# A recommendation tower in fp32 on one core: 50 full steps per slice, a third looked-up group, transposes on VectorE and layers in 32-column tiles

## The chip, the core and the metric

The kernel runs on one core of a Trainium2 chip. The metric is device time in microseconds (us) of one launch, lower is better. Engines are called as in the profile: PE is TensorE (matmuls), PEld its weight loads, DVE is VectorE, ACT is ScalarE, POOL is GpSimd, SP is SyncE.

## What is computed

For 2048 samples, 40 embedding rows of 32 numbers are looked up (tables of 1,000 to 125,000 rows). Every pair of the 40 fields gives one number, and three dense layers follow. Cut to that:

```python
e = jnp.stack([tbl_0[ids[:, 0]], ..., tbl_39[ids[:, 39]]], axis=1)      # 2048 x 40 x 32
z = jnp.einsum('bke,kef,bkf->bk', e[:, I], W, e[:, J])                  # 780 pairs i<j, W: 780 x 32 x 32
h = jnp.concatenate([z, dense_ctx], axis=1)                             # 796 columns
h = jnp.maximum(h @ W_top1 + b_top1, 0.0)                               # 512
h = jnp.maximum(h @ W_top2 + b_top2, 0.0)                               # 256
y = h @ W_top3                                                          # 1
```

## The kernel before

**Tiling.** The batch is cut into 4 slices of 512 samples. The 40 fields form 10 groups of 4, so a group's embeddings are one tile of 128 partitions (4 fields by 32) by 512 samples, kept in `eT` (14 slots). A step is a pair of groups (g, s) with s up to g: 55 steps per slice, in the order of g. For s < g, `make_units` multiplies each of the four fields of s (32 rows) with a 32x128 block of weights, four matmuls side by side in the array (L409), into four PSUM banks, two "units" of two banks each. DVE multiplies each unit with the tile of g (`multiply`, L267). `reduce` (L434) then sums over the 32 rows of each field with a 128x32 selector, one matmul per bank, side by side in four column tiles of `zbank`. A step with s = g has the six pairs inside a group and is one unit: two 64-row matmuls (L415), one multiply, two reduces. After each 8 steps ACT copies `zbank` into `zs` (L333), one of 7 input tiles of the first layer. In the last step of a slice four small matmuls add the 16 dense inputs (L429). All of it is fp32, and each fp32 matmul is two instructions in the trace. PSUM has eight banks: `ring` with three units (6 banks), `zbank`, and `misc`.

**Groups 0 and 1** are looked up without a gather: DVE builds a one-hot tile from the ids (`build_hot`, L253), 8 chunks per group, and PE multiplies it with the table split into three bf16 parts (`look_up`, L384, 12 matmuls per chunk in 32-column tiles) into `misc`. The table is split at the start by ACT and DVE.

**Groups 2 to 9** are gathered by POOL, 16 indirect DMAs per group and slice (L230, 128 rows each), samples on partitions. PE turns them with four 128x128 transposes into `misc` (`turn`, L393), and ACT copies the result into `eT` (L306). POOL goes on to the same group of the next slice when that has been turned.

**Layers.** The three layers of slice s run during slice s+1: 38 products per slice (4 x 7, 2 x 4 and 2), each one 128x128 matmul (L446; 128x1 for the last layer) into `misc`, which ACT takes. The last slice's layers run at the end, with 6 of the products moved before it.

**Order.** Everything is laid out by hand. The PE program of a step is: `make_units` of step j, then whatever the tables `TURN_AT`, `MLP_AT` and `LOOK_AT` put at j, then `reduce` of step j-1. `make_units` waits once for both of its units:

```python
                free = u + UNITS[j] - RING
                if free > 0:
                    pe.wait_ge(multiplied, free)
```

DVE goes through the multiplies in the same order, with the hot tiles built two steps ahead of their use. SP issues the loads, at the start the broadcast ids (`idb`), then the weights; for each later slice `idb` again.

Of the kernel before, what the change touches and what calls it, by code (L numbers as in the profile page):

```python
# [7 lines left out]
P = 128  # L8
B = 2048
F = 40  # L10
D = 32
NS = 4
N = B // NS
NT = N // P
GS = P // D
NG = F // GS
HG = 2
GG = NG - HG
PV = 125
# [3 lines left out]
STEPS = [(g, s) for g in range(NG) for s in range(g + 1)]  # L23
ROW = [g * (g + 1) // 2 for g in range(NG + 1)]
NJ = len(STEPS)
KT = (NJ + SPT - 1) // SPT
UNITS = [2 if g != s else 1 for g, s in STEPS]
UOFF = [sum(UNITS[:j]) for j in range(NJ + 1)]
NU = UOFF[-1]
LAST = NJ - 1  # L30

# [22 lines left out]
FIRST_TURN_AT = {2: 2, 3: 5, 4: 9, 5: 14, 6: 20, 7: 27, 8: 35, 9: 44}  # L54
FIRST_LOOK_AT = [(10, 14), (15, 20)]
TAIL_AT = LAST - KT + 2


def turn_at(s, j):
    table = TURN_AT if s else FIRST_TURN_AT  # L60
    return next((g for g in table if table[g] == j), None)
# [11 lines left out]
def look_at(s, j, kts):  # L73
    if s == NS - 1:
        return []
    return [(g, k) for g in range(HG) for k in spread((LOOK_AT if s else FIRST_LOOK_AT)[g], kts[g], j)]

# [8 lines left out]

def misc_order(kts):

    uses = [("e", 0, g) for g in range(HG)]
    for s in range(NS):  # L90
        for j in range(NJ):
            g = turn_at(s, j)
            if g is not None:
                uses.append(("e", s, g))
            uses += [("mlp", s - 1, t) for t, k in mlp_at(s, j) if k == MLP_K[t] - 1]
            uses += [("e", s + 1, g) for g, k in look_at(s, j, kts) if k == kts[g] - 1]
    return {use: n for n, use in enumerate(uses)}


def filled(place, use):  # L100

    return sum(n <= place[use] and not (what == "e" and i < HG) for (what, _, i), n in place.items())


def build(nc, vocab, ids_oh, ids_g, ctxT, w_pairs, w1, w2, vecs, consts, tables, scratch, out):
    kts = [vocab[g * GS] // PV for g in range(HG)]
    KTM = max(kts)
    HOTS = sum(kts)
    assert all(v == kts[i // GS] * PV for i, v in enumerate(vocab[:HG * GS]))
    place = misc_order(kts)  # L110

    with ExitStack() as ctx:
# [10 lines left out]
        wres = sb("wres", [P, NJ, P], F32)  # L123
        eT = sb("eT", [P, ES, N], F32)
        enat = sb("enat", [P, GG, NT, P], F32)
        idx = sb("idx", [P, GG, NS, NT, GS], I32)
        idraw = sb("idraw", [P, HG * GS * B // P], I32)
        idhalf = sb("idhalf", [P, HG * GS * B // P], F16)
        idb = sb("idb", [P, HG, GS, N], F16)
        hot = sb("hot", [P, OR, GS, N], BF16)  # L130
        tsplit = [sb(f"tsplit{g}", [P, 3, GS, kts[g], D], BF16) for g in range(HG)]
        prod = sb("prod", [P, PQ, 4, N], F32)
        zs = sb("zs", [P, ZS, N], F32)
        w1s = sb("w1s", [P, KT, H1], F32)
# [4 lines left out]
        dense = sb("dense", [DENSE, NS, N], F32)  # L139
# [4 lines left out]
        def half_of_prod(g, half):  # L144
            flat = prod[:].rearrange("p q a n -> p (q a n)")[0:PV]
# [18 lines left out]
        idhalf_out = sem("idhalf_out")  # L164
        con_in = sem("con_in")
# [423 lines left out]
```

## Time and profile before

| | us |
|---|---|
| median of 3 runs | 747.66 (745.9 to 747.95) |
| the profiled execution, own time | 745.44 |
| its span in the trace | 743.6 |
| first multiply starts | 36.0 |
| slices 0 to 3 begin at | 36.0, 198.5, 372.8, 542.6 |
| last multiply ends | 709.3 |

A slice is taken to begin with its first multiply on DVE. PE is busy 91% of the span, POOL's queue of gathers 67% with 0.3 us between two of them, DVE 70%. The busy share of PE is an average over stages that wait for different things, so the stages are read apart below. In the timeline, a row is a run of equal instructions: its start, how long it lasted until its last end, and in brackets how long the engine had been idle and for whom. Matmuls overlap, so what a group costs is the distance to the start of the next group, not its length.

### The profile page before, as it was taken

The numbers are of one execution on the slowest core, as the hardware profiler recorded it, in microseconds if no ns is written. First come the engines' busy times: TensorE is split into PE (matmuls) and PEld (weight loads), VectorE is DVE, ScalarE is ACT, GpSimd is POOL, SyncE is SP. The second block draws the span as 40 slices with busy tenths as digits, with TensorE's granted clock in tenths as the row PEclk, the third lists the DMA queues.
The fourth block names the chain that finished last, engine by engine and source line by source line (L and its number), as shares of the span: only waits on it lengthen the run. The fifth ranks groups of instructions, "written<-read, shape, count | busy, mean of one in ns | idle before, by whom it ended". The sixth has DMA issues, their size and how long they took to land.

```text
span 743.6 us, 10396 instructions
## 1 busy us (share of the span) xinstructions
PE 676.1 (91%) x4432; PEld 187.3 (25%) x4432; DVE 519.1 (70%) x469; ACT 64.9 (9%) x101; POOL 497.3 (67%) x516
## 2 busy tenths in 40 slices
PE   0794888888999899999999999999999999999998
PEld 0321222112222222222222222222222222222233
DVE  2783888888765566799966667799975566678810
ACT  2100000000001101100001001100011011010011
POOL 6777777777777777777777777777777777720000
PEclk9996999999999999999999999999999999999999
DMA  6930020000000000000300000000000000000000
GB/s 168 341 52 14 14 71 14 14 14 14 15 15 13 14 14 14 13 14 14 69 15 14 13 14 15 14 13 13 13 15 13 15 14 14 13 5 1 1 1 0
DMA packets 25189, 20.93 MB, mean 28 GB/s; under 512 B 10044, under 2 KB 23972, under 8 KB 25000
## 3 DMA queue, kind: packets, MB, share of 16 engines
q0 software_dynamic: 16384, 8.42, 6.6%
q1 hardware_dynamic: 6560, 10.56, 4.8%
q10 hardware_dynamic: 2200, 1.30, 0.6%
q8 instruction: 35, 0.57, 0.3%
q14 instruction: 10, 0.08, 0.0%
HBM read 20.20 MB, written 0.04 MB: 27 GB/s over the span
## 4 chain that ended last, share of the span: by engine, by line
PE 56%; POOL 25%; issue 9%; DVE 9%; DMA 1%; ACT 0%; DVEq 0%
POOL enat L230 25%; PE ring L409 16%; PE zbank L434 15%; PE misc L446 14%; DVE prod L267 8%; PE ring L446 4%; PE ring L415 4%; PE misc L393 2%; PE misc L384 1%; PE zbank L429 0%; DVE hot L253 0%; DMA enat<-table,idx 0%; DMA idx<-ids_g 0%; ACT h L313 0%; ACT zs L333 0%
## 5 line engine op out<-in xcount | busy, mean ns | idle before, releaser
L230 POOL DMA_INDIRECT enat<-table,idx x512 | 497.1, 971 | 158.4 <-issue 155.4
L267 DVE TENSOR_TENSOR prod<-ring,eT 128x1024 f32<-128x1024 f32 x400 | 472.0, 1219 | 158.2 <-PE ring L409 136.7
L434 PE MATMUL zbank<-prod,con 128*32 128x512 f32 x1600 | 235.9, 604 | 1.3 <-DVE prod L267 0.7
L409 PE MATMUL ring<-eT,wres 32*128 32x512 f32 x1440 | 206.2, 642 | 22.5 <-DVE prod L267 22.3
L409 PEld LDWEIGHTS ring<-eT,wres 32*128 32x128 f32 x1440 | 56.4, 183 | 178.9 <-DVE prod L267 162.2
L446 PE MATMUL misc<-zs,w1s 128*128 128x512 f32 x182 | 95.2, 629 | 0.7 <-ACT zs L333 0.7
L384 PE MATMUL misc<-hot,tsplit 125*32 125x512 bf16 x768 | 51.5, 395 | 22.4 <-DVE hot L253 21.7
L434 PEld LDWEIGHTS zbank<-prod,con 128*32 128x32 f32 x1600 | 38.4, 108 | 129.0 <-DVE prod L267 59.7
L253 DVE TENSOR_SCALAR hot<-idb,con 125x2048 bf16<-125x2048 f16 x64 | 47.9, 771 | 16.4 <-PE misc L384 16.3
L415 PE MATMUL ring<-eT,wres 64*128 64x512 f32 x160 | 45.2, 641 | 0.0
L446 PEld LDWEIGHTS misc<-zs,w1s 128*128 128x128 f32 x182 | 29.3, 188 | 62.3 <-issue 60.7
L306 ACT ACTIVATE eT<-misc 128x512 f32<-128x512 f32 x40 | 23.9, 598 | 197.6 <-PE misc L393 117.0
L333 ACT ACTIVATE zs<-zbank 128x512 f32<-128x512 f32 x28 | 16.7, 597 | 271.5 <-PE zbank L434 271.5
L393 PE MATMUL misc<-con,enat 128*128 128x128 f32 x128 | 21.3, 290 | 17.6 <-DMA enat<-table,idx 17.5
L384 PEld LDWEIGHTS misc<-hot,tsplit 125*32 125x32 bf16 x768 | 17.4, 98 | 67.6 <-issue 55.5
L446 PE MATMUL misc<-h,w2s 128*128 128x512 f32 x48 | 25.4, 631 | 0.0
L393 PEld LDWEIGHTS misc<-con,enat 128*128 128x128 f32 x128 | 13.7, 143 | 42.2 <-issue 42.2
L415 PEld LDWEIGHTS ring<-eT,wres 64*128 64x128 f32 x160 | 12.0, 184 | 33.1 <-issue 10.5
L310 ACT ACTIVATE h<-misc,vec 128x512 f32<-128x512 f32 x13 | 9.0, 689 | 127.7 <-PE misc L446 127.7
L446 PE MATMUL ring<-zs,w1s 128*128 128x512 f32 x42 | 18.2, 592 | 0.0
L446 PEld LDWEIGHTS misc<-h,w2s 128*128 128x128 f32 x48 | 7.6, 188 | 16.5 <-issue 16.5
L446 PEld LDWEIGHTS ring<-zs,w1s 128*128 128x128 f32 x42 | 8.0, 190 | 10.0 <-issue 10.0
(23 smaller groups left out, 44.5 us busy)
## 6 DMA issues: line engine op xcount, KB each, us to landing
enat<-table,idx POOLq DMA_INDIRECT x512, 2.3
idb<-scratch SPq DMA_DIRECT2D x8, 512.0 KB, 6.2
w1s<-w SPq DMA_DIRECT2D x1, 1792.0 KB
prod<-table ACTq DMA_DIRECT2D x8, 125.0 KB
wres<-w_pairs SPq DMA_DIRECT2D x1, 640.0 KB, 12.2
wres<-w_pairs SPq DMA_DIRECT2D x1, 576.0 KB, 10.7
wres<-w_pairs SPq DMA_DIRECT2D x1, 512.0 KB, 9.2
w2s<-w SPq DMA_DIRECT2D x1, 512.0 KB, 17.1
```

The source lines that it names most:

```text
L230: pool.indirect_dma_start(out=enat[:, g - HG, t, f * D:(f + 1) * D], out_offset=None, in_=tables[g * GS + f], in_offset=bass.IndirectOffse ...
L253: nc.vector.tensor_scalar(hot[0:PV, n % OR], idb[0:PV, g], vcol[g][0:PV, k:k + 1], None, ALU.is_equal).then_inc(hot_ready, 1)
L267: nc.vector.tensor_tensor(prod[:, step % PQ, 2 * h:2 * h + 2], ring[:, u % RING], e_g, ALU.mult).then_inc(multiplied, 1)
L306: nc.scalar.activation(eT[:, e_slot(s, g)], misc[:], ACT.Copy).then_inc(misc_taken, 1)
L310: return nc.scalar.activation(h1[:, t], src, ACT.Relu, bias=b1c[:, t:t + 1])
L333: nc.scalar.activation(zs[:, (s * KT + k) % ZS], zbank[:], ACT.Copy).then_inc(z_taken, 1)
L384: mm = nc.tensor.matmul(misc[f * D:(f + 1) * D], tsplit[g][0:PV, part, f, k], hot[0:PV, n % OR, f], start=(k == 0 and part == 0), stop=(k ...
L393: mm = nc.tensor.transpose(misc[:, t * P:(t + 1) * P], enat[:, g - HG, t], ident)
L409: mm = nc.tensor.matmul(ring[:, (u + a // 2) % RING, a % 2], wres[a * D:(a + 1) * D, j], e_s[a * D:(a + 1) * D], start=True, stop=True)
L415: mm = nc.tensor.matmul(ring[:, u % RING, i], wres[i * 2 * D:(i + 1) * 2 * D, j], e_s[i * 2 * D:(i + 1) * 2 * D], start=True, stop=True)
L434: mm = nc.tensor.matmul(zbank[a * D:(a + 1) * D], pick, prod[:, step % PQ, a], start=fresh, stop=last, skip_group_check=True)
L446: return nc.tensor.matmul(dst, w, x, start=(k == 0), stop=(k == MLP_K[t] - 1))
```

## The change

- **Steps.** The one-unit steps (g, g) are joined in twos: for odd g one step (g, g) holds the inner pairs of g-1 and g. A slice has 50 steps, all of two units, four banks, two multiplies and four reduces; 100 multiplies per slice, as before.
- **Waits.** `make_units` waits for the ring before each unit, not once for both.
- **Look-ups.** Fields are sorted by table size, and three groups are looked up for slices 0 to 2, two for slice 3 (`HOT`): 88 chunks where there were 64, over 128 rows (tables padded). POOL gathers 464 times where there were 512.
- **Gathers** come out as 32-sample blocks, four fields on the partitions of four 32-row blocks, from one joined table per group; DVE adds the field's first row to the indices at the start. DVE transposes each gathered group by 32x32 blocks right into `eT` (29 times, 128x512), ahead of the group's first multiply. PE's transposes and ACT's copies of them are gone.
- **Layers.** Each 128x128 product is issued as four 128x32 ones. The products now stand in steps 1 to 31, without gaps.
- **Dense inputs** are loaded into 4 rows of each 32-row block of the seventh input tile (`zlast`), so L429's matmuls are gone, and ACT copies that tile in four pieces.
- **Last slice.** 12 products of first-layer tiles 1 to 3 run in steps 33 to 44 and are kept with their bias in `h1`; 5 of tile 0 in steps 45 to 49, one after. At the end DVE adds the rest and takes the maximum with 0. The second layer goes over its inputs in the order in which they come.
- **Start.** Tables are one DMA per group, loaded with the first weights on ACT's queue; DVE splits table g+1 between the hot tiles.

```diff
+HOT = [3, 3, 3, 2]
-STEPS = [(g, s) for g in range(NG) for s in range(g + 1)]
+STEPS = [(g, s) for g in range(1, NG) for s in range(g + g % 2)]
+STEPS = [(g, s) if s < g else (g, g) for g, s in STEPS]
-TURN_AT = {2: 1, 3: 4, 4: 9, 5: 14, 6: 20, 7: 27, 8: 35, 9: 44}
-MLP_AT = [(5, 9), (10, 14), (15, 20), (21, 27), (28, 31), (31, 34), (34, 35)]
-LOOK_AT = [(36, 44), (45, 55)]
-FIRST_LOOK_AT = [(10, 14), (15, 20)]
+MLP_AT = [(1, 7), (7, 13), (13, 19), (19, 25), (25, 28), (28, 31), (31, 32)]
+FIRST_LOOK_AT = {2: [(8, 12), (19, 24)], 3: [(8, 12), (13, 18), (19, 24)]}
+LOOK_AT = {2: [(32, 41), (41, 50)], 3: [(32, 38), (38, 44), (44, 50)]}
+PART_AT = {1: (33, 37), 2: (37, 41), 3: (41, 45)}
+HELD_AT, HELD_K = (45, 50), 5
...
+            def turn_group(s, g):
+                dve.wait_ge(gathered[g - G0], 16 * NB * sum(g >= h for h in HOT[:s + 1]))
+                wait_slot(dve, s, g)
+                nc.vector.transpose(eT[:, e_slot(s, g)], enat[:, g - G0]).then_inc(e_turned, 1)
 
             def multiply(s, j):
...
-                    dve.wait_ge(misc_taken, place["e", s, g] + 1)
+                    if g >= HOT[s]:
+                        turn_group(s, g)
+                    wait_group(dve, s, g)
...
-            def turn(s, g):
-                wait_misc(("e", s, g))
-                pe.wait_ge(gathered[g - HG], (s + 1) * 16 * NT * GS)
-                for t in range(NT):
-                    mm = nc.tensor.transpose(misc[:, t * P:(t + 1) * P], enat[:, g - HG, t], ident)
-                mm.then_inc(misc_full, 1)
...
-                free = u + UNITS[j] - RING
-                if free > 0:
-                    pe.wait_ge(multiplied, free)
+                for h in range(2):
+                    u = s * NU + 2 * j + h
+                    if u >= RING:
+                        pe.wait_ge(multiplied, u - RING + 1)
...
-                return nc.tensor.matmul(dst, w, x, start=(k == 0), stop=(k == MLP_K[t] - 1))
+                rows = w.shape[1]
+                for c in range(0, rows, D):
+                    e = min(c + D, rows)
+                    mm = nc.tensor.matmul(dst[c:e], w[:, c:e], x, start=(k == first), stop=(k == MLP_K[t] - 1),
+                                          skip_group_check=True)
+                return mm
...
+            pe.wait_ge(z_taken, s * KT + KT - 1)
+            mlp_product(s, 0, KT - 2, misc[:])
+            reduce(s, LAST)
+            for t in range(1, H1 // P):
+                for k in range(PART_K, KT - 1):
+                    mlp_product(s, t, k, tail_bank(t), first=PART_K)
+            pe.wait_ge(z_taken, s * KT + KT)
+            for t in range(H1 // P):
+                mlp_product(s, t, KT - 1, tail_bank(t)).then_inc(tail_full, 1)
```

The PE program early in slice 1, where the layers of slice 0 run; before (L409 and L415 are the units, L446 the layers, L393 a group's transposes, L434 the reduces):

```order
L434 MATMUL zbank<-prod,con 32x512 x4
L409 MATMUL ring<-eT,wres 128x512 x4
L446 MATMUL misc<-zs,w1s 128x512
L434 MATMUL zbank<-prod,con 32x512 x4
L415 MATMUL ring<-eT,wres 128x512 x2
L393 MATMUL misc<-con,enat 128x128 x4
L434 MATMUL zbank<-prod,con 32x512 x4
```

The same stretch of PE now (L473 the units, L500 the layers, L484 the reduces):

```order
L484 MATMUL zbank<-prod,con 32x512 x4
L473 MATMUL ring<-eT,wres 128x512 x4
L500 MATMUL misc<-zs,w1s 32x512 x8
L484 MATMUL zbank<-prod,con 32x512 x4
L473 MATMUL ring<-eT,wres 128x512 x4
L500 MATMUL misc<-zs,w1s 32x512 x4
L484 MATMUL zbank<-prod,con 32x512 x4
```

Layer products have the reduces' shape now, stand right ahead of them, and no transposes stand between.

DVE in slice 0, behind the looked-up groups' hot tiles; before:

```order
L267 TENSOR_TENSOR prod<-ring,eT 128x1024 x2
L253 TENSOR_SCALAR hot<-idb,con 125x2048 x2
L267 TENSOR_TENSOR prod<-ring,eT 128x1024 x2
L253 TENSOR_SCALAR hot<-idb,con 125x2048
L267 TENSOR_TENSOR prod<-ring,eT 128x1024 x132
```

DVE at the same place now:

```order
L300 TENSOR_SCALAR hot<-idb,con 128x2048
L321 TENSOR_TENSOR prod<-ring,eT 128x1024 x6
L306 STREAM_TRANSPOSE eT<-enat 128x512
L321 TENSOR_TENSOR prod<-ring,eT 128x1024 x16
L306 STREAM_TRANSPOSE eT<-enat 128x512
```

Each gathered group's transpose stands ahead of its first multiply, and DVE waits there for the gather.

## Rows read from the trace of the kernel before

**Rows 1.** The page, part 4: the chain that ended last, by engine.

```profile
PE 56%; POOL 25%; issue 9%; DVE 9%; DMA 1%; ACT 0%; DVEq 0%
```

**Rows 2.** Windows by slice, then the tail: length, busy per engine, PEclk, DMA share, GB/s.

```profile
36.00:198.50 162.50, 134.47 (x1024) 34.56 (x1027) 128.50 (x117) 9.56 (x16) 123.20 (x130) 0.96 0.13 26
198.50:372.80 174.30, 167.55 (x1112) 46.12 (x1108) 128.11 (x117) 14.88 (x24) 132.85 (x137) 1.00 0.10 20
372.80:542.60 169.80, 167.42 (x1112) 46.11 (x1108) 127.93 (x116) 14.88 (x24) 129.58 (x133) 1.00 0.08 14
542.60:709.30 166.70, 162.46 (x920) 42.43 (x916) 118.15 (x100) 13.68 (x22) 85.88 (x91) 1.00 0.06 10
709.30:743.60 34.30, 30.62 (x84) 11.86 (x76) 0.04 (x1) 5.31 (x8) 0.00 (x0) 1.00 0.00 1
```

**Rows 3.** Windows: slice 2 up to the last step with no hot tiles.

```profile
372.80:490.10 117.30, 116.87 (x632) 31.77 (x628) 77.76 (x68) 11.89 (x19) 88.96 (x94) 1.00 0.08 14
```

**Rows 4.** Timeline of PE, a step with one layer product, slice 1.

```profile
306.17 1.14 PE L409 MATMUL ring<-eT,wres 32*128 32x512 f32 x8
307.24 1.12 PE L446 MATMUL misc<-h,w2s 128*128 128x512 f32 x2
308.30 1.06 PE L434 MATMUL zbank<-prod,con 128*32 128x512 f32 x8
309.29 1.14 PE L409 MATMUL ring<-eT,wres 32*128 32x512 f32 x8
```

**Rows 5.** Timeline of PE, a step with transposes, then one with a look-up chunk.

```profile
317.21 0.66 PE L393 MATMUL misc<-con,enat 128*128 128x128 f32 x4
317.80 1.07 PE L434 MATMUL zbank<-prod,con 128*32 128x512 f32 x8
318.79 1.14 PE L409 MATMUL ring<-eT,wres 32*128 32x512 f32 x8
319.86 0.83 PE L384 MATMUL misc<-hot,tsplit 125*32 125x512 bf16 x12
320.52 1.03 PE L434 MATMUL zbank<-prod,con 128*32 128x512 f32 x4
321.48 1.14 PE L409 MATMUL ring<-eT,wres 32*128 32x512 f32 x8
```

**Rows 6.** Timeline of DVE, two steps with nothing but units and reduces, slice 0.

```profile
156.18 2.35 DVE L267 TENSOR_TENSOR prod<-ring,eT 128x1024 f32<-128x1024 f32 x2 [0.17 <-PE ring L409]
158.71 2.35 DVE L267 TENSOR_TENSOR prod<-ring,eT 128x1024 f32<-128x1024 f32 x2 [0.17 <-PE ring L409]
```

**Rows 7.** Timeline of DVE in the look-up stage of slice 2.

```profile
495.32 0.74 DVE L253 TENSOR_SCALAR hot<-idb,con 125x2048 bf16<-125x2048 f16 x1
495.98 2.34 DVE L267 TENSOR_TENSOR prod<-ring,eT 128x1024 f32<-128x1024 f32 x2
498.24 0.74 DVE L253 TENSOR_SCALAR hot<-idb,con 125x2048 bf16<-125x2048 f16 x1
```

**Rows 8.** Windows of line L230 alone (POOL busy, count): two groups each.

```profile
3.00:45.40 42.40, 32.59 (x32) 1.00 0.81 238
127.00:167.00 40.00, 30.23 (x32) 1.00 0.08 14
310.00:352.00 42.00, 32.55 (x32) 1.00 0.07 14
```

**Rows 9.** Timeline of PE: the longest wait for a gather.

```profile
67.22 1.09 PE L393 MATMUL misc<-con,enat 128*128 128x128 f32 x4 [10.66 <-DMA enat<-table,idx]
```

**Rows 10.** Timeline of the start: ACT, DVE, PE.

```profile
12.61 1.06 ACT L289 ACTIVATE tsplit<-prod 125x1024 bf16<-125x1024 f32 x1
...
20.74 3.51 DVE L253 TENSOR_SCALAR hot<-idb,con 125x2048 bf16<-125x2048 f16 x5
...
21.68 7.08 PE L384 MATMUL misc<-hot,tsplit 125*32 125x512 bf16 x96 [21.68 <-DVE hot L253]
...
29.46 5.37 PE L384 MATMUL misc<-hot,tsplit 125*32 125x512 bf16 x96 [0.70 <-ACT eT L306]
```

**Rows 11.** Timeline of PE after the last multiply.

```profile
713.68 18.19 PE L446 MATMUL ring<-zs,w1s 128*128 128x512 f32 x42
...
739.52 1.88 PE L446 MATMUL ring<-h,vec 128*1 128x512 f32 x4 [0.78 <-ACT h L313]
```

More of the change, by code:

```diff
@@ L84, in e_slot, with unit_after, last_source_use, turned @@
     return (s * NG + g) % ES
+def unit_after(s, g, src):
+    return s * NU + 2 * STEPS.index((g, src)) + 2
+def last_source_use(s, g):
+    return unit_after(s, NG - 1, g if g < NG - 2 else NG - 1)
+def turned(s, g):
+    return sum(NG - h for h in HOT[:s]) + g - HOT[s] + 1
+def loads(s, g):
+    return sum(g < h for h in HOT[:s + 1])
 def misc_order(kts):
[L89 removed]
+    uses = [("e", 0, g) for g in range(HOT[0])]
     for s in range(NS):
         for j in range(NJ):
[L92 to L94 removed]
             uses += [("mlp", s - 1, t) for t, k in mlp_at(s, j) if k == MLP_K[t] - 1]
             uses += [("e", s + 1, g) for g, k in look_at(s, j, kts) if k == kts[g] - 1]
+            uses += [("part", s, t) for t, k in part_at(s, j) if k == PART_K - 1]
     return {use: n for n, use in enumerate(uses)}
 def filled(place, use):
[L102 to L106 removed]
+    return sum(n <= place[use] and what != "e" for (what, _, _), n in place.items())
+def build(nc, kts, ids_oh, ids_g, ctxT, w_pairs, w1, w2, vecs, consts, hot_tables, tables, scratch, out):
     KTM = max(kts)
[L108 to L109 removed]
+    CH = [sum(kts[:HOT[s]]) for s in range(NS)]
     place = misc_order(kts)
+    GG = NG - G0
+    def chunk(s, g, k):
+        return sum(CH[:s]) + sum(kts[:g]) + k
     with ExitStack() as ctx:
@@ L192, in tail_bank, with wait_group, wait_slot @@
             return ring[:, (t - 1) // 2, (t - 1) % 2] if t else misc[:]
+        def wait_group(engine, s, g):
+            if g < HOT[s]:
+                engine.wait_ge(misc_taken, place["e", s, g] + 1)
+            else:
+                engine.wait_ge(e_turned, turned(s, g))
+        def wait_slot(engine, s, g):
+            was = s * NG + g - ES
+            if was >= 0:
+                before, group = divmod(was, NG)
+                engine.wait_ge(u_ready, last_source_use(before, group))
+                if group >= NG - 2:
+                    engine.wait_ge(multiplied, before * NU + NU)
         block = ctx.enter_context(nc.Block())
@@ L375, in look_up @@
             def look_up(s, g, k):
-                n = s * HOTS + sum(kts[:g]) + k
+                n = chunk(s, g, k)
                 if k == 0:
                     wait_misc(("e", s, g))
-                    if s == 0:
+                    if loads(s, g) == 1:
                         pe.wait_ge(part_lo, g + 1)
@@ L457, in _ @@
             pe.wait_ge(con_in, 16)
-            for g in range(HG):
+            for g in range(HOT[0]):
                 for k in range(kts[g]):
@@ L549, in constants, with hot_table @@
         vcol[:, g, :k] = np.arange(P)[:, None] * k + np.arange(k)
-    return np.concatenate([sel, dsel, vcol.reshape(P, -1), np.eye(P, dtype=np.float32)], axis=1)
+    first = np.cumsum([[0] + vocab[g * GS:g * GS + GS - 1] for g in range(G0, NG)], axis=1)
+    return np.concatenate([sel, vcol.reshape(P, -1), np.repeat(first.T, D, axis=0).astype(np.float32)], axis=1)
+def hot_table(tabs, k):
+    t = np.zeros((GS, P * k, D), np.float32)
+    for f, tab in enumerate(tabs):
+        t[f, :tab.shape[0]] = tab
+    return t.reshape(GS, P, k, D).transpose(1, 0, 2, 3)
 def kernel(dense_ctx, ids, W_top1, b_top1, W_top2, b_top2, W_top3, L0_rec_W, **tables):
@@ L573 @@
         "vecs": _np.concatenate([_np.asarray(x).reshape(-1, P).T for x in (b_top1, b_top2, W_top3)], axis=1),
-        "consts": constants(kts),
+        "consts": constants(kts, vocab),
     }
-    for i, f in enumerate(order):
-        arrays[f"table{i}"] = tabs[f]
+    for g in range(NH):
+        arrays[f"hot_table{g}"] = hot_table(of_group[g], kts[g])
+    for g in range(G0, NG):
+        arrays[f"table{g}"] = _np.concatenate(of_group[g])
     arrays = {k: _np.ascontiguousarray(v) for k, v in arrays.items()}
```

361 lines of the change are left out of this document (187 added, 174 removed).

## The prediction, made blind

> **What bounds the kernel now.** I read the chain of waits first: PE has 56% of it, POOL 25% [rows 1]. POOL's share is the first third of the span. PE waits there for gathers, once for 10.66 us [rows 9]: POOL needs 20.0 us per group (40.0 for two), 21 to 21.2 while loads run [rows 8], so 8 groups are 160 us, and slice 0 takes 162.5 [rows 2]. Windows by slice show what comes later: in slices 2 and 3 PE is busy 167.42 of 169.8 us and 162.46 of 166.7, DVE 128 and 118 [rows 2]. So from slice 2 on PE is the bound, but not everywhere. I read the timeline for what a group of matmuls costs, from its start to the next one's. Units 1.07, a product of a layer 1.06, four reduces 0.99 [rows 4]. A group's transposes 0.59 [rows 5]. A look-up chunk 0.66, and the reduces behind it 0.96 [rows 5]. In the tail, 42 instructions of products take 18.19, which is 0.43 each or 0.85 per product [rows 11]. So a product costs 0.20 more between units and reduces than behind another product. DVE needs 2.26 for a step's two multiplies and 0.66 for a hot tile [rows 7].
>
> From these come three kinds of step. With a product, PE needs 3.12 and DVE 2.3: PE sets it. With a chunk, PE needs 2.7 and DVE 2.92 [rows 7]: DVE sets it. With neither, PE needs 2.06 and DVE 2.3, but the step takes 2.53, with DVE idle for 0.17 and waiting for units [rows 6]: both units wait for one multiply, so multiply, units, multiply form a loop.
>
> The prices give slice 2's first 36 steps back: 28 x 2.06 + 8 x 2.05 (steps inside a group) + 26 groups of products x 1.06 + 12 more products x 0.85 + 7 x 0.59 = 116; the row says 117.3 [rows 3].
>
> **The change, part by part.**
> *Products in 32-column tiles.* Bounds for a product standing ahead of reduces: 0.85 (behind its like) and 1.06 (today's). The nearest row is the chunk, which has the new shape and stands in the same place: 12 bf16 matmuls at 0.66, against 12/4 x 0.213 = 0.64 from the streaming rate (half of 0.427), and the reduces behind it are no dearer, 0.96 [rows 5]. So I take 0.85, and 2.90 for a step with one product (1.07 + 0.85 + 0.98), 3.76 with two.
>
> *Joined inner pairs.* A (g, g) step was 1.06 + 0.99. Two of them become 1.92 + 0.99, since the four 64-row matmuls run two at a time: 1.2 less, five times a slice.
>
> *PE's transposes* leave: 8 x 0.59 per slice. DVE gets one of its own per gathered group. No row shows it. Half of a multiply's elements would be 0.6; the upper bound I take is a whole step's 2.3 [rows 7]; below nothing is excluded, as DVE had no such work. I take 0.6, as the nearest row per element. It is hidden in product steps (DVE is free for 0.6 of 2.9); it counts in the others. DVE waits for the gather in its own order, and the multiplies behind it wait too.
>
> The Trainium skill, VectorE: DVE Perf Modes, The three transpose paths, gives 311 ns for 128x128 bf16 on VectorE; four of these make 1.24 us, an estimate by that page. No run here shows it. By it the sum would be 7 us more.
>
> *Waits per unit.* The first unit may now start one multiply earlier. If the two halves run side by side though they start apart, the loop opens, and a bare step is DVE's 2.3.
>
> *Third looked-up group.* 8 chunks x 0.66 more for PE and for DVE in slices 0 to 2; POOL has 7 groups.
>
> **The sum.**
> Start: ACT is held by issuing DMAs until about 11 and splits at 12.61; the first hot tile is at 20.74, look-ups take 7.1 + 0.7 + 5.4 [rows 10]. Now there are 6 DMAs to issue, so the hot tiles wait for the ids, some 14.5 (they are issued at 8.3), then 8 hot tiles, a table's last parts 2.4, 8 more, 1.2, 8 more: the first multiply at about 37, in place of 36.
> Slice 0: DVE 50 x 2.28 + 24 x 0.66 + 7 x 0.6 + 2% for coupling = 137, so 37 + 140 = 177 with the inner-pair steps. POOL has group 9 ready at about 4 + 7 x 20.4 + 2.8 (each later load of ids costs two to three us, rows 8) + 1.3 = 153; from there 10 steps and a transpose are 24: 177.5. A tie; I take 177.5.
> Slices 1 and 2, steps 0 to 31: 2.35 + 24 x 2.90 + 7 x 3.76 + 4 x 0.85 (second inner halves) + 0.5 for step 1, which waits for the four-piece copy = 102.2. Steps 32 to 49: DVE 18 x 2.28 + 24 x 0.66 + 2 x 0.6 = 58.1, and 2% as in slice 2, where 51.6 by these prices took 52.5 (169.8 less 117.3): 59.3. Together 161.5; PE needs 54 for the second part, so it is not late there. POOL's 7 groups are 140 us plus loads, less than a slice; group 7 of slice 1 comes out even with its step, for which I add 1: 162.5 and 161.5.
> Slice 3: 102.2 + 2.9 + 12 x 2.90 + 5 x 2.90 + 0.85 = 155.3.
> Last multiply ends: 177.5 + 162.5 + 161.5 + 155.3 = 657.
> Tail: it had 32 products; now 1 + 6 + 4 + 8 + 2 = 21, the first of them and the last reduce beside the last multiplies. 6 + 4 + 8 = 18 x 0.85 = 15.4, reduces 1, relu 0.95, one last product 0.85 + 0.2, copy and store 2.2: 20.5 against 34.3 [rows 2, 11]. DVE's add and maximum, about 1.1 per tile, lie under two products, 1.7.
> Span 677; before, its own time was 1.8 above the span, and the median 2.2 above that: **about 680**, 9% less.
>
> Where it comes from: start and slice 0 -21, slices 1 to 3 -12, -8, -11, tail -14.
>
> **The rivals.**
> *The columns still pay.* If 32-column fp32 products are told apart from reduces (other operands, other weights), each of 3 x 31 + 17 = 110 groups keeps its 0.20: +22, 702. The chunk's row speaks against it.
> *Long transposes.* At 1.24, 11 of them stand in DVE-bound steps: +7, 687. At 2.3, +1.7 for each of these and 0.8 for the 15 in product steps: about +30, 710.
> *Slower: halves that don't overlap.* The four unit matmuls run together because they are issued together. With a wait between the halves they may run one after the other: 0.85 for each of 180 such steps, where PE is or becomes the bound: about +130, 810. It turns into a loss from 0.37 us a step on (67 / 180). For it: nothing in the trace has a wait inside a group. Against it: in product steps both waits have long been met. A milder form, only where the halves start apart, costs 0.3 in the 27 bare steps of slice 0: +8, 688.
> The Trainium skill, TensorE: Matmul & The Clock Gate, The mechanism, says that matmuls start and end strictly in program order. By it the milder form is what happens, 688. The row speaks of units issued together only, so it stands open [rows 4].
> *POOL again.* A gather from a joined table could take longer. At 1.5 us in place of 1.25, 464 of them are 696 us, and POOL sets the end near 745, no change. The rows are of the same 128 bytes, so I give it little.
>
> **Chances.** Forecast (670 to 686) 0.57; transposes of 1.24 us (687) 0.10; units that start apart and stretch their group (688) 0.09; columns still pay 0.08; transposes of 2.3 0.06; halves that don't overlap 0.04; POOL 0.02; faster than 670 0.04, if the start is earlier or the look-up stage less DVE-bound. The likeliest gives 680. The range, 666 to 704, has the forecast, both of the mild cases and the columns, 0.84 in all. A measurement tells 0.3% from no change, 2.2 us: faster 0.94, same 0.01, slower 0.05.
>
> **What would show it.** PE: one product, from its start to the reduces', 0.85 and not 1.06; a bare step 2.3 and not 2.53 on DVE. DVE: the transpose's length; look-up steps of 3.3. No wait of PE for a gather, and of DVE at most 2 us at a time. Slices of about 141, 162, 161 and 155, tail 20. Units starting apart whose group is much longer than 1.07, or a clock below 1.00 after a long wait, would prove it wrong.

## The result and the profile after

| | before | after |
|---|---|---|
| median (4 runs each) | 747.35 | 682.19 (680.82 to 684.08) |
| ratio | | 0.9133, interval 0.9107 to 0.9158 |
| the profiled execution, own time | 745.44 | 682.39 |
| its span | 743.6 | 680.6 |

The forecast was 680, with a range of 666 to 704. Lengths by slice are read from one profiled execution of each kernel. The page of the kernel after, parts 1, 4 and 5:

```profile
PE 649.8 (95%) x5424; PEld 181.9 (27%) x5424; DVE 556.8 (82%) x538; ACT 56.4 (8%) x86; POOL 456.7 (67%) x468
...
PE 79%; POOL 12%; issue 4%; DMA 2%; ACT 1%; DVE 1%; SPq 0%; DVEq 0%
...
L306 DVE STREAM_TRANSPOSE eT<-enat 128x512 f32<-128x512 f32 x29 | 20.3, 700 | 4.7 <-DMA enat<-table,idx 4.7
```

PE is busy 95% of the span, DVE 82%. The chain has PE at 79% where it had 56, and POOL at 12% where it had 25 [rows 1]. The transpose's row is the one that no row of before could give: 0.70 us each, and 4.7 us of idle time in front of all 29, for gathers.

Windows of the kernel after, with the columns of [rows 2]: the four slices and the tail, then slices 1 and 2 in two parts each, steps 0 to 31 (products) and 32 to 49 (look-ups), then three windows round a place in slice 0.

```profile
38.60:189.00 150.40, 143.11 (x1084) 41.16 (x1088) 136.72 (x132) 5.38 (x9) 114.45 (x119) 0.98 0.20 38
189.00:349.60 160.60, 159.92 (x1384) 45.34 (x1380) 137.44 (x132) 12.44 (x20) 122.83 (x125) 1.00 0.11 20
349.60:504.60 155.00, 154.01 (x1288) 43.03 (x1284) 131.66 (x123) 11.85 (x19) 118.43 (x121) 1.00 0.09 14
504.60:659.20 154.60, 153.92 (x1220) 39.63 (x1216) 122.53 (x108) 12.72 (x20) 74.74 (x80) 1.00 0.06 10
659.20:680.60 21.40, 19.19 (x168) 5.24 (x160) 3.17 (x6) 5.00 (x8) 0.00 (x0) 1.00 0.01 2
189.00:291.80 102.80, 102.12 (x808) 26.37 (x804) 81.59 (x74) 8.86 (x14) 78.13 (x82) 1.00 0.10 14
291.80:349.60 57.80, 57.80 (x580) 18.96 (x576) 55.85 (x58) 3.58 (x6) 44.70 (x44) 1.00 0.14 32
349.60:452.40 102.80, 102.12 (x808) 26.38 (x804) 80.96 (x73) 8.86 (x14) 77.81 (x83) 1.00 0.09 14
452.40:504.60 52.20, 51.89 (x484) 16.65 (x480) 50.70 (x50) 2.99 (x5) 40.62 (x39) 1.00 0.09 14
110.00:119.00 9.00, 9.00 (x94) 2.75 (x88) 7.14 (x7) 0.60 (x1) 6.81 (x8) 1.00 0.75 134
119.00:124.00 5.00, 1.66 (x12) 0.30 (x4) 0.93 (x2) 0.60 (x1) 3.78 (x5) 0.94 0.42 109
124.00:130.00 6.00, 4.94 (x20) 1.22 (x20) 4.41 (x4) 0.00 (x0) 4.59 (x5) 0.50 0.10 16
```

Against [rows 2], and against the sum of the prediction:

| part | before | after | difference | predicted length |
|---|---|---|---|---|
| start | 36.0 | 38.6 | +2.6 | 37 |
| slice 0 | 162.5 | 150.4 | -12.1 | 140.5 |
| slice 1 | 174.3 | 160.6 | -13.7 | 162.5 |
| slice 2 | 169.8 | 155.0 | -14.8 | 161.5 |
| slice 3 | 166.7 | 154.6 | -12.1 | 155.3 |
| tail | 34.3 | 21.4 | -12.9 | 20.5 |
| span | 743.6 | 680.6 | -63.0 | 677 |

The span is 3.6 us above the 677 of the prediction, but two parts are much farther off: slice 0 took 9.9 us more than predicted and slice 2 took 6.5 less. They nearly cancel. The experiments below are mostly about these two and about which part of the change brings what.

**A product step.** Timeline of PE and of DVE in the kernel after, slice 2:

```profile
386.70 1.14 PE L473 MATMUL ring<-eT,wres 32*128 32x512 f32 x8
387.77 1.06 PE L500 MATMUL misc<-zlast,w1s 128*32 128x512 f32 x8
388.65 1.04 PE L484 MATMUL zbank<-prod,con 128*32 128x512 f32 x8
389.62 1.14 PE L473 MATMUL ring<-eT,wres 32*128 32x512 f32 x8
...
385.02 2.36 DVE L321 TENSOR_TENSOR prod<-ring,eT 128x1024 f32<-128x1024 f32 x2 [0.57 <-PE ring L473]
387.29 0.70 DVE L306 STREAM_TRANSPOSE eT<-enat 128x512 f32<-128x512 f32 x1
388.03 2.35 DVE L321 TENSOR_TENSOR prod<-ring,eT 128x1024 f32<-128x1024 f32 x2
```

From start to start: units 1.07, a product 0.88 (388.65 - 387.77), reduces 0.97, so 2.92 for the step where [rows 4] had 3.12. DVE's idle 0.57 per step is PE's; the transpose falls into such a gap.

**The wait in slice 0.** Timeline of SP, DVE and PE in the kernel after:

```profile
110.30 1.46 SPq L249 DMA_DIRECT2D idb<-scratch  x3
...
123.04 0.71 DVE L306 STREAM_TRANSPOSE eT<-enat 128x512 f32<-128x512 f32 x1 [4.66 <-DMA enat<-table,idx]
...
119.53 1.13 PE L473 MATMUL ring<-eT,wres 32*128 32x512 f32 x4
125.06 2.08 PE L473 MATMUL ring<-eT,wres 32*128 32x512 f32 x4 [4.41 <-DVE prod L321]
127.07 1.94 PE L484 MATMUL zbank<-prod,con 128*32 128x512 f32 x8
```

SP issues the ids of slice 2's looked-up groups (three loads of 512 KB) at 110.30, 110.70 and 111.25. POOL issued the last two gathers of group 7 behind them, by 113.6, and DVE could transpose only at 123.04. In that time the DMA engines are 0.75 busy, where 0.1 is usual (windows above). PE is idle for 4.41, and in the window from 124 to 130 its granted clock is 0.50, the lower of its two levels (1.2 GHz): the reduces at 127.07 last 1.94 where they last 1.04 elsewhere.

**Steps with neither product nor look-up.** Timeline of DVE and of PE in slice 0 of the kernel after:

```profile
145.40 14.01 DVE L321 TENSOR_TENSOR prod<-ring,eT 128x1024 f32<-128x1024 f32 x12
...
148.89 1.17 PE L473 MATMUL ring<-eT,wres 32*128 32x512 f32 x8
150.07 1.06 PE L484 MATMUL zbank<-prod,con 128*32 128x512 f32 x8
151.06 1.48 PE L473 MATMUL ring<-eT,wres 32*128 32x512 f32 x8
152.55 1.07 PE L484 MATMUL zbank<-prod,con 128*32 128x512 f32 x8
```

Twelve multiplies run without a gap, 2.34 per step in place of 2.53 with its 0.17 of waiting [rows 6]. The units' groups last 1.17 and 1.48, since their halves start apart, and no wait follows.

**The start and the tail.** Timeline of POOL and DVE at the start of the kernel after, then of PE and DVE in its tail:

```profile
5.83 1.10 POOL L279 DMA_INDIRECT enat<-table,idx  x1 [5.38 <-DVE idx L330]
...
15.60 3.40 DVE L300 TENSOR_SCALAR hot<-idb,con 128x2048 bf16<-128x2048 f16 x5 [4.00 <-DMA idb<-scratch]
...
666.93 2.76 PE L500 MATMUL ring<-zlast,w1s 128*32 128x512 f32 x24
669.51 7.05 PE L500 MATMUL ring<-h,w2s 128*32 128x512 f32 x64
...
668.04 0.69 DVE L347 TENSOR_TENSOR h<-ring,h 128x512 f32<-128x512 f32 x1 [8.89 <-PE ring L500]
668.77 0.43 DVE L349 TENSOR_SCALAR h<-h 128x512 f32<-128x512 f32 x1
```

POOL starts 1.8 us later than the 4 of the prediction, and the hot tiles wait for their ids until 15.60, 1.1 later. In the tail PE goes from the first layer to the second without a wait, over DVE's add and maximum.

### The profile page after: what moved, and what is told of

It is laid out like the page before. It is cut to its first block, busy times and chain, and to the rows that moved or that the text cites. A ratio compares the mean times of both kernels' runs of the same rounds, so it can differ in the third digit from the quotient of the medians.

```text
span 680.6 us, 12355 instructions
## 1 busy us (share of the span) xinstructions
PE 649.8 (95%) x5424; PEld 181.9 (27%) x5424; DVE 556.8 (82%) x538; ACT 56.4 (8%) x86; POOL 456.7 (67%) x468
## 4 chain that ended last, share of the span: by engine, by line
PE 79%; POOL 12%; issue 4%; DMA 2%; ACT 1%; DVE 1%; SPq 0%; DVEq 0%
PE ring L473 31%; PE zbank L484 23%; PE misc L500 19%; POOL enat L279 12%; PE misc L453 4%; PE ring L500 2%; DMA enat<-table,idx 2%; ACT zlast L399 1%; DMA con<-consts 1%; DVE prod L321 1%; DVE eT L306 0%; DVE idx L330 0%; ACT yrow L372 0%; SPq L251 0%; DVE hot L300 0%
## 5 line engine op out<-in xcount | busy, mean ns | idle before, releaser
L279 POOL DMA_INDIRECT enat<-table,idx x464 | 456.5, 984 | 146.4 <-issue 141.1
L473 PE MATMUL ring<-eT,wres 32*128 32x512 f32 (+1 forms) x1600 | 272.4, 640 | 7.3 <-DVE prod L321 7.2
L484 PE MATMUL zbank<-prod,con 128*32 128x512 f32 x1600 | 212.2, 597 | 0.3
L473 PEld LDWEIGHTS ring<-eT,wres 32*128 32x128 f32 (+1 forms) x1600 | 84.0, 184 | 197.0 <-issue 106.3
L500 PE MATMUL misc<-zs,w1s 128*32 128x512 f32 x720 | 93.4, 603 | 2.0 <-ACT zlast L399 2.0
L453 PE MATMUL misc<-hot,tsplit 128*32 128x512 bf16 x1056 | 68.7, 391 | 18.9 <-DVE hot L300 18.9
L484 PEld LDWEIGHTS zbank<-prod,con 128*32 128x32 f32 x1600 | 47.4, 110 | 110.5 <-issue 74.3
L300 DVE TENSOR_SCALAR hot<-idb,con 128x2048 bf16<-128x2048 f16 x88 | 65.6, 774 | 8.6 <-PE misc L453 4.7
L453 PEld LDWEIGHTS misc<-hot,tsplit 128*32 128x32 bf16 x1056 | 23.1, 98 | 76.7 <-issue 52.8
L500 PEld LDWEIGHTS misc<-zs,w1s 128*32 128x32 f32 x720 | 15.7, 108 | 68.2 <-issue 68.2
L500 PE MATMUL misc<-h,w2s 128*32 128x512 f32 x192 | 24.3, 601 | 0.0
L306 DVE STREAM_TRANSPOSE eT<-enat 128x512 f32<-128x512 f32 x29 | 20.3, 700 | 4.7 <-DMA enat<-table,idx 4.7
L500 PE MATMUL misc<-zlast,w1s 128*32 128x512 f32 x104 | 13.8, 604 | 0.0
L500 PEld LDWEIGHTS misc<-h,w2s 128*32 128x32 f32 x192 | 4.4, 108 | 17.2 <-issue 17.2
L500 PE MATMUL ring<-h,w2s 128*32 128x512 f32 x64 | 7.0, 592 | 0.0
```

The lines of the kernel that those rows point to most:

```text
L279: pool.indirect_dma_start(out=enat[:, g - G0, b * D:(b + 1) * D], out_offset=None, in_=tables[g - G0], in_offset=bass.IndirectOffsetOnAxis ...
L300: nc.vector.tensor_scalar(hot[:, n % OR], idb[:, g], vcol[g][:, k:k + 1], None, ALU.is_equal).then_inc(hot_ready, 1)
L306: nc.vector.transpose(eT[:, e_slot(s, g)], enat[:, g - G0]).then_inc(e_turned, 1)
L453: mm = nc.tensor.matmul(misc[f * D:(f + 1) * D], tsplit[g][:, part, f, k], hot[:, n % OR, f], start=(k == 0 and part == 0), stop=(k == kts ...
L473: mm = nc.tensor.matmul(ring[:, u % RING, i], wres[rows, block], eT[rows, slot], start=True, stop=True)
L484: mm = nc.tensor.matmul(zbank[a * D:(a + 1) * D], pick, prod[:, step % PQ, a], start=(m == 0), stop=(z_tile_done(j) is not None), skip_gro ...
```

## The experiments

Medians of the kernel before on the same chips were 747.2 (the first four experiments on "after": wide products, one wait, double transposes, two groups), 748.0 (ids later, one chunk, one group less, narrow products before) and 747.17 (the last three). Lengths by slice are from each one's profiled execution; the start of an unchanged start stage came out between 37.6 and 39.1 in them, so a difference of the medians of 1.5 us or less is not read.

### The ids of slice 2 loaded later

```diff
             for s in range(1, NS):
                 sp.wait_ge(hot_ready, chunk(s, 0, 0))
+                if s == 2:
+                    sp.wait_ge(e_turned, turned(0, NG - 1))
                 load_ids_broadcast(s)
```

> The changed kernel (682.2) with the ids for slice 2's look-ups loaded only when slice 0's last group has been transposed. In the changed kernel these 1.5 MB come at 110 us and group 7's last gathers, issued by 113.6, land only at 123: DVE waits 4.7 us, PE 5.2, and the granted clock is 0.50 for the 6 us behind it. Theory, that the load delays the gather: the wait goes and the low clock with it, slice 0 takes about 144 in place of 150.4: 676. Rival, that POOL is late by itself (1.33 us per gather beside hot tiles in place of 1.25): the wait shrinks by a microsecond or two: 681.

675.01 (673.94 to 675.48), 7.2 less than the kernel after. Window of slice 0, and the timeline of DVE in its last third:

```profile
37.60:181.20 143.60, 140.36 (x1084) 40.83 (x1088) 136.66 (x131) 5.37 (x9) 109.47 (x113) 1.00 0.23 42
```

```profile
156.59 0.70 DVE L308 STREAM_TRANSPOSE eT<-enat 128x512 f32<-128x512 f32 x1
157.32 11.75 DVE L323 TENSOR_TENSOR prod<-ring,eT 128x1024 f32<-128x1024 f32 x10
```

Slice 0 is 6.8 shorter (143.6 for 150.4), the other slices are unchanged (160.5, 155.1, 154.5), no transpose waits, and the clock is 1.00 throughout. The load took the 6.8: 4.7 as a wait and some 2 by the clock behind it. It is a load that was never late itself; it was early, and in the gathers' way. The recorded rival, that POOL is late by itself, falls: here POOL issued the last gather of group 7 by 114.13, 0.5 later than in the kernel after, and yet DVE transposed the group at 117.59 without a wait.

It seems to matter which of the two goes out first, and that changes from one execution to the next. In the traces of three of the kernels below the load stands where it does in the kernel after, but its first part went out behind the start of the last gather of group 7: at 111.75 for 111.51 (wide products), 113.43 for 111.95 (one wait) and 114.06 for 112.58 (double transposes). None of the three has a wait for a gather. In the last two DVE came to the transpose only at 121.44 and 122.06, which would have hidden a late landing too; the first, at 119.74, is the better witness.

### One wait for both units, twice

```diff
+                free = s * NU + 2 * j + 2 - RING
+                if free > 0:
+                    pe.wait_ge(multiplied, free)
                 for h in range(2):
                     u = s * NU + 2 * j + h
-                    if u >= RING:
-                        pe.wait_ge(multiplied, u - RING + 1)
```

> The changed kernel with one wait for both units, as before. Theory: only bare steps feel it, 2.35 to 2.53 us on DVE. Slice 0 has some 27 of them, 5 us; look-up and product steps stay as they are, since DVE or PE is the bound there. About 687. Rival, that starting the units apart stretches their group and costs something: 682 or below. A second rival, that the look-up steps (3.2 us for DVE with 1.33 hot tiles) rest on the split wait too: 45 such steps at up to 0.2 us more, 695.

683.7, only 1.5 more than after, slices 152.0, 160.8, 155.3, 154.5. That says little: this kernel is slower ahead of the place where the kernel after waits for its gather, and that wait was gone, so the one hid the other. It also has a stretch at the lower clock of its own in slice 0 (0.51 from 81 to 84, behind 3 us in which PE was busy for 1.16). So it was made again where no gather is late, on the kernel with the later ids.

> e5 with one wait for both units. e2 made the same edit where slice 0 had 4.7 us of waiting for a gather, which can have hidden the loss. Theory: 17 bare steps behind slice 0's group 7 go from 2.35 to 2.53 us on DVE, 3 us, and the joined steps there wait once for both halves, 1 us: 679. Rival, that the split wait is worth nothing because DVE's 0.17 us of idle time per step is made good elsewhere: 675.

683.62, 8.6 more than 675.01. Slice 0 takes 150.7 for 143.6, the others 160.8, 155.3 and 154.5. Timeline of DVE, one of this kernel's steps with units and reduces alone, the rest alike:

```profile
169.02 2.35 DVE L323 TENSOR_TENSOR prod<-ring,eT 128x1024 f32<-128x1024 f32 x2 [0.17 <-PE ring L476]
```

The 0.17 of [rows 6] is back, step for step (2.53). From step 24 on slice 0 takes 4.9 more, which is 25 such steps by 0.18 and a little; 2.2 come before it, 1.5 of them already in steps 0 to 4, ahead of the hot tiles. The split wait is worth some 7 us, all in slice 0.

### Products 128 columns wide again

```diff
-                for c in range(0, rows, D):
-                    e = min(c + D, rows)
-                    mm = nc.tensor.matmul(dst[c:e], w[:, c:e], x, start=(k == first), stop=(k == MLP_K[t] - 1),
-                                          skip_group_check=True)
-                return mm
+                return nc.tensor.matmul(dst, w, x, start=(k == first), stop=(k == MLP_K[t] - 1),
+                                        skip_group_check=True)
```

> The changed kernel (682.2 us) with each layer product as one 128x128 matmul again. My theory, that a product in the reduces' shape saves the extra 0.20 us of a group between units and reduces: steps with products go from 2.92 to 3.12 us, 110 groups in all, about +22 us: 704. Rival, that the shape is worth nothing and the gain in these steps came from the joined inner pairs and the absent transposes: 682. The tail's 20 products lie behind their like and should cost 0.85 each in both shapes.

700.0 (697.47 to 704.68), 17.8 more, though the work in the array is the same. Timeline of PE, a product step of slice 2:

```profile
408.92 1.14 PE L473 MATMUL ring<-eT,wres 32*128 32x512 f32 x8
409.99 1.13 PE L497 MATMUL misc<-zlast,w1s 128*128 128x512 f32 x2
411.05 1.06 PE L484 MATMUL zbank<-prod,con 128*32 128x512 f32 x8
412.04 1.14 PE L473 MATMUL ring<-eT,wres 32*128 32x512 f32 x8
```

The product is 1.06 again (411.05 - 409.99) and the step 3.12, as in [rows 4]. Slices 1 to 3 take 165.8, 161.0 and 163.6: +5.2, +6.0 and +9.0, together 20.2, where 110 groups by 0.20 are 22. Slice 0, which has no products, is 6.0 shorter because its gather was not late in this execution, which hides some of the price in the total. The reduces behind a wide product take 0.99 for 0.97, so the 0.20 is 0.18 in the product and 0.02 in the reduces. That the shape of the products costs it is shown; what in the engine takes the time is not.

### The same narrowing in the kernel before

```diff
-                return nc.tensor.matmul(dst, w, x, start=(k == 0), stop=(k == MLP_K[t] - 1))
+                rows = w.shape[1]
+                for c in range(0, rows, D):
+                    e = min(c + D, rows)
+                    mm = nc.tensor.matmul(dst[c:e], w[:, c:e], x, start=(k == 0), stop=(k == MLP_K[t] - 1),
+                                          skip_group_check=True)
+                return mm
```

> The kernel before (747.2), its layer products alone made of four 128x32 matmuls. Theory: 0.20 us for each group of products between units and reduces: 3 x 26 + 6 = 84, so 17 us less: 730. Rival, that the shape pays only with the other edits (no transposes or halves of steps between): well above 735. A part may be given back in slice 1, which waits for gathers until about 245 us: then 732.

735.3 for 748.0, 12.7 less. By slice: 171.9, 166.1 and 160.8 for slices 1 to 3, that is -2.4, -3.7 and -5.9. In slices 1 to 3 a single product takes 0.88 as in the kernel after, so each group of products gives its 0.20. The waits of this kernel have part of the reason that it is not the 17 expected:

```profile
PE misc L393 <- DMA enat<-table,idx: 19.5, 7, 10.7
```

PE waits for gathers 7 times and 19.5 us in all (5 times and 17.5 without the edit); the two new waits are in slices 1 and 2. The clock has another part: besides the stretch round the longest wait, which both kernels have, this one has two stretches of 3.4 us at 0.50, from 110.4 and from 229.8, and slice 0, where nothing was edited, is 1.3 longer. In slice 3, where nothing waits for a gather, 5.9 of the 6.2 expected come. The narrow products pay in full only where the gathers leave room.

### Each transpose made twice

```diff
             def turn_group(s, g):
                 ...
+                nc.vector.transpose(junk[:], enat[:, g - G0])
                 nc.vector.transpose(eT[:, e_slot(s, g)], enat[:, g - G0]).then_inc(e_turned, 1)
```

> The changed kernel with each DVE transpose made twice, once into a spare tile: 29 more of 0.70 us (0.74 from one start to the next). Theory: the 15 in product steps and the 2 of slice 3 in steps with products are hidden, where DVE is idle for 0.57 us a step; 7 in slice 0 and 4 in look-up steps cost their length: 11 x 0.74, about +8: 690. Rival, that DVE has slack everywhere because PE is busy 95%: 682. Rival, that each one delays the multiplies and PE cannot make it good: 29 x 0.74, +21: 703.

684.6, 2.4 more than after. That total misleads, since the 6.8 us of the late gather and its clock are absent from this execution. Slice 0 takes 148.4, which is 2.0 less than after but 4.8 more than the kernel with the later ids, where no gather is late either. Its steps with a transpose are some 0.59 longer, so the seven extra ones cost about 4.1, close to their full length; a stretch of 3.4 us at 0.50 from 83.0 has the rest.

Slices 1 to 3 take 161.9, 156.3 and 155.6: +1.3, +1.3 and +1.0 for seven or eight extra transposes of 0.70, about 5 us of DVE work in each. In slice 1 the product steps take 1.1 of that and the look-up steps 0.2. So a second transpose costs at most 0.2 there. Against the later ids that makes some 8 us, as the theory had it, but with another split: the four in look-up steps cost as little as those in product steps, 0.1 to 0.2 each.

In the look-up steps of slice 1 PE is busy for 57.80 of 57.80 (windows above), and this does not make PE the bound. Timeline of PE in the kernel after, a look-up step of slice 1:

```profile
309.09 1.37 PE L473 MATMUL ring<-eT,wres 32*128 32x512 f32 x8
310.39 1.48 PE L453 MATMUL misc<-hot,tsplit 128*32 128x512 bf16 x24
```

The units take 1.30 from start to start there, and not 1.07, since their second half waits for DVE. DVE's busy 55.85 leaves 1.95, and into that the extra transposes can go.

### Two looked-up groups in every slice

```diff
-HOT = [3, 3, 3, 2]
+HOT = [2, 2, 2, 2]
```

> The changed kernel with two looked-up groups in each slice, so 64 chunks and 512 gathers. If the gathers are the next bound of slices 0 and 1 (20 to 21 us per group, 8 groups in place of 7): group 9 of slice 0 is ready about 16 us later, 8 chunks (5 us) less on DVE; slice 0 ends near 200 instead of 189, slice 1 at about 355 and the end about +6: 688. Rival, that the third group's chunks are dearer than the gathers they save: 16 to 24 chunks x 0.66 less, 670.

724.68, 42.5 more, although the first multiply starts 8.1 earlier (30.5). The expectation was far off. Windows of slices 2 and 3 of this kernel, and its waits:

```profile
371.30:536.30 165.00, 157.84 (x1292) 43.78 (x1284) 132.53 (x124) 11.84 (x19) 125.72 (x129) 0.98 0.10 14
536.30:701.20 164.90, 158.10 (x1220) 40.37 (x1216) 122.63 (x108) 12.71 (x20) 93.64 (x99) 0.97 0.08 11
```

```profile
DVE eT L306 <- DMA enat<-table,idx: 52.2, 14, 8.5
```

Every slice is POOL's now: 168.0, 172.8, 165.0 and 164.9, or 8 groups by 20.6. I had set POOL's work against the slices of before (163 to 174), but the slices had become 155, and 8 groups don't fit in that. With the 14 waits come nine stretches at the lower clock (0.957 on average over the span). Much of what the other parts of the change save exists only because the third group is looked up.

### One chunk per step in slice 0, then one group less

On the kernel with the later ids; the second on top of the first:

```diff
-FIRST_LOOK_AT = {2: [(8, 12), (19, 24)], 3: [(8, 12), (13, 18), (19, 24)]}
+FIRST_LOOK_AT = {2: [(8, 12), (19, 24)], 3: [(8, 16), (16, 24), (24, 32)]}
```

> As e5, and slice 0's 24 chunks for slice 1 stand one to a step in steps 8 to 31, where there were eight in steps 8 to 11, 13 to 17 and 19 to 23. Theory: two chunks in a step make DVE wait for PE to free a hot tile (0.86 us each time, 8 times), one to a step is 2.95 us like the look-up steps of slice 2: 3 to 4 us less than e5: 672. Rival, that DVE's total sets slice 0 and placing changes nothing: as e5. A second rival: hot tiles beside the gathers slow POOL, groups 6 to 8 come late and eat it: 678.

678.96, 3.9 more than with two chunks in a step, and not less as my theory had it. The first look-up steps are faster (step 12 begins 34.5 after the start of the slice, not 39.6), and then DVE meets gathers that have not come, 3.46 us at 94.33 and 0.54 at 115.83: slice 0 145.2 for 143.6. The waits moved, and with the clock behind the longer one (0.995 mean) more was lost than won. The profiled execution is the fastest of the four (677.2), and shows 1.6 of the 3.9 in slice 0 and 0.9 in the start; the rest was not seen in a trace.

```diff
-HOT = [3, 3, 3, 2]
+HOT = [3, 3, 2, 2]
```

> As e6, and slice 2 looks up two groups in place of three, so 8 groups are gathered in slices 2 and 3. It saves 8 chunks in slice 1's look-up steps, 5.5 us, if the gathers have room: in the changed kernel slice 2's gathers are issued 38 to 45 us ahead of their transposes, slice 3's 17 to 27. Theory, from the run with two groups everywhere, that 8 groups per slice (165 us) is more than a slice takes and PE's clock falls in the waits: slice 3 becomes gather-bound, group 7 ready at about 581: 12 to 18 us more than e6, about 684. Rival, that the lead is enough: 5 less than e6.

691.1, 12.1 more than that. Timeline of DVE in slice 3, its longest wait:

```profile
547.45 0.71 DVE L308 STREAM_TRANSPOSE eT<-enat 128x512 f32<-128x512 f32 x1 [7.38 <-DMA enat<-table,idx]
```

Slice 1, which looks up for slice 2, loses 8 chunks and is 5.5 shorter (155.1), as 8 by 0.66 says. Slices 2 and 3 are 4.7 and 10.6 longer (159.8, 165.1). Slice 0 is 4.2 longer too, but this edit changes nothing in it: its gathers came later against DVE in this execution. The waits for gathers come to 19.2 in all, 6.3 of them in slice 0. This prices a looked-up group: 5.5 paid, 15 received.

### The last slice's products back in the tail

On the kernel with the later ids:

```diff
-PART_AT = {1: (33, 37), 2: (37, 41), 3: (41, 45)}
-PART_K = 4
+PART_AT = {}
+PART_K = 0
```

with ACT taking all four tiles of the first layer, and DVE's add and maximum left out.

> e5 (675.0) with the 12 first-layer products of steps 33 to 44 of the last slice at the end again, and ACT taking all four tiles there, with no add on DVE. Theory: a product in a bare step costs 2.92 less 2.35, 0.57 us, since DVE was the bound there, and 0.85 in the tail: 12 x 0.85 more at the end, 12 x 0.57 less before it, +3.3: 678.3. Rival, that a moved product costs the same at both places, PE being busy all the time: 675.

679.7 (677.82 to 681.1), 4.7 more. Windows of slice 3 and of the tail, then the timeline of PE:

```profile
498.10:646.20 148.10, 147.19 (x1124) 38.70 (x1120) 121.93 (x108) 10.65 (x17) 78.38 (x84) 1.00 0.08 10
646.20:677.90 31.70, 29.52 (x264) 8.36 (x256) 0.00 (x0) 7.07 (x11) 0.00 (x0) 1.00 0.00 1
```

```profile
647.96 15.63 PE L496 MATMUL ring<-zs,w1s 128*32 128x512 f32 x144
663.41 1.04 PE L496 MATMUL misc<-zlast,w1s 128*32 128x512 f32 x8
```

Slice 3 is 6.4 shorter (154.5 before this edit) and the tail 10.3 longer. The 12 products took 0.53 each in their slice, where part of each lay beside DVE's multiplies, and take 0.86 each behind the last multiply (18 in the 15.45 between these two rows). Of the tail's 12.9, then, 10.3 are these products, and 6.4 of that came back as a longer slice 3: some 4 us net.

### Hot tiles built one step ahead

On the kernel with the later ids:

```diff
-HOT_LEAD = 2
+HOT_LEAD = 1
```

> e5 with hot tiles built one step ahead of their use, not two. In slice 0's steps with two chunks DVE waits 0.87 us for PE to free a hot tile, since only four exist. Theory, that the gathers are within 2 us of being slice 0's bound (group 9 was ready at 155, its transpose came at 156.5): the waits go but a gather wait comes, 673.5 to 675. Rival, that DVE is the bound alone: 8 x 0.87 less, 668. A second rival: one step's lead is too short and PE waits for hot tiles in the later slices, 0.3 us in 40 steps: above 680.

673.42 (672.24 to 674.17), ratio 0.901 (0.8997 to 0.9023), the lowest median of all. The later ids alone had 0.9019 (0.9001 to 0.9036), so the totals don't tell the two apart; the slices do, for one execution of each. In the kernel after, DVE's hot tiles wait for PE to free one; its timeline shows this first at 61.18, and its waits have the sum of eight (us in total, times, longest):

```profile
61.18 1.41 DVE L300 TENSOR_SCALAR hot<-idb,con 128x2048 bf16<-128x2048 f16 x2 [0.86 <-PE misc L453]
```

```profile
DVE hot L300 <- PE misc L453: 4.7, 8, 0.9
```

The same line of the waits with a lead of one step:

```profile
DVE hot L302 <- PE misc L455: 0.8, 2, 0.5
```

Slice 0 takes 141.4 for 143.6, and two transposes wait for their gathers, 1.29 and 0.63; slice 1 takes 0.7 more (161.2). So DVE and POOL are within 2 us of each other in slice 0, and the order of DVE's work alone has little more to give there.

## Why the prediction was right, and where it was not

**What held.**
- *Products in 32-column tiles:* 0.88 as a group for the 0.85 taken, the step 2.92 for 2.90, steps 0 to 31 102.8 for 102.2. Undone, slices 1 to 3 lose 20.2 us. The rival by which the columns still pay fell, and the row that had spoken against it, the chunk's [rows 5], was the right one to go by.
- *Waits per unit:* bare steps of 2.34 for 2.3, and undone 7 us more in slice 0. In the kernel after the units' halves start apart and their group lasts up to 1.48, but PE needs some 2.06 of a step of 2.34, so a stretched group is hidden. The rival of 688 had the stretch right and its price wrong. By the Trainium skill, TensorE: Matmul & The Clock Gate, The mechanism, matmuls start and end in program order, which is what I had derived that rival from; no row here contradicts the order, but its consequence, 0.3 in each bare step, is not there: one wait (2.53) is slower than two (2.34).
- *Transposes:* 0.70 long, near the 0.6 taken. Doubled, they cost about 0.6 each in slice 0, where the sum had counted them, and at most 0.2 each in the slices with products, where it had most of them hidden. The Trainium skill, VectorE: DVE Perf Modes, The three transpose paths, has 311 ns for 128x128 bf16, and my estimate from four of these was 1.24; 0.70 for 128x512 fp32 in one instruction is little more than half, so the rival of 687 fell.
- *Joined inner pairs:* the units of two of them 1.92 from start to start, as taken (the join alone was not undone). *The tail*, 21.4 for 20.5, with DVE's add and maximum under the products.

**What failed, by the steps of the sum.**
- *"POOL has group 9 ready at ... 153", "A tie; I take 177.5":* slice 0 ended at 189.0. POOL's half of the tie held: it issued the last gather of group 9 by 153.55. (The terms printed for it add up to 150.9 and not to 153, but nothing hung on that.) DVE's half failed: it transposed group 9 only at 164.33, without a wait, and from there the slice took 24.6 for the 24 of the sum. 1.6 of the 11.5 is the start (the hot tiles at 15.60 for 14.5). Of the other 9.9, 6.8 are the id load for slice 2 and the clock behind the wait, by the later ids. I had given each load of ids "two to three us" of POOL's issue rate, as [rows 8] show for groups under loads; but the price was not in the issue. It was in the landing, at the one group that was just due. 2.2 are the two-chunk steps, by slice 0 with the lead of one step, where I had 2% for coupling. 0.9 stay open.
- *"Together 161.5" for slice 2:* measured 155.0. The sum had 24 chunks in the look-up steps of both slices 1 and 2, but slice 2 looks up for slice 3, where `HOT` says two groups: 16 chunks. 8 by 0.66 is 5.3, and the window says 52.2 for the 59.3 I had; with 57.8 in slice 1 the difference between the two is 5.6. This was read wrongly from the change, not from the trace; so was "in slices 0 to 2" for the third group's chunks, which are worked off at the start and in slices 0 and 1.
- *The third group* stood in the sum as a cost of PE and DVE and as "POOL has 7 groups". That sum is right as it came out, but it hides what the group does: the two-groups experiment gives 42 us, the largest of all parts, since it takes POOL's bound out from under the others.

The forecast of 680 was thus good by two misses of opposite sign, +9.9 and -6.5. That the total came so near is luck in these two parts. With the first put right the kernel runs in 675, and no slower with the lead of one step (673.4). Two of the signs that the prediction named as proof against it did appear, units' groups of 1.48 and a clock of 0.50; the first turned out to be free in bare steps, the second is in the 6.8. Its "of DVE at most 2 us at a time" was broken once, by 4.66.

## What to carry to other kernels

Price each kind of step by the engine that bounds it, then set every other queue's whole work against the new, shorter stage and not against the old one: 8 groups of gathers made PE wait 17.5 us in all with slices of 163 to 174 us; with the slices of the changed kernel they made DVE wait 52.2 and cost 42 us. A bulk load that is issued as soon as its buffer is free can delay small transfers that are due; issue it behind them if its own data is wanted much later. A product of 128 columns between groups of 32 columns cost more here than the same work in their shape, so compare a group's distance behind its like and behind another.

## What the runs showed of the hardware

- A 128x128 fp32 product between 32-column groups takes 1.06 from start to start, the same product as four 32-column tiles 0.88; behind its like it took 0.87 wide (18.19 for 21 products [rows 11]) and 0.86 narrow (15.45 for 18, the late tail above).
- Gathers that have a landing in the trace of the kernel after landed 2.4 us after issue by the median, 3.7 at most. The last one of group 7, issued by 113.6 behind 1.5 MB of loads, has none; by the end of DVE's wait it took until 123, some 9 us, while POOL went on issuing (5 in the 5 us from 119 to 124).
- Round a stall of PE of 4.4 us (to 125.06) the granted clock was 0.50 from 124 to 130, some 2 us lost on top of a 4.7 us wait. It fell elsewhere behind less: in the one-wait kernel PE was busy for 1.16 of the 3 us from 78 to 81, and the clock was 0.51 from 81 to 84. In the two-group kernel, with 14 waits, the mean over the span was 0.957.
- VectorE transposes 128x512 fp32 by 32x32 blocks in 0.70 us in one instruction; a second one in a DVE-bound step made the step 0.59 longer.
